# A graph layer with residual and norm: tile order of the first two units, ring depths and the place of the sums

### Which function is being tuned?

```python
def ref(feats, node_adj, edge_adj, node_weight, node_bias, edge_weight, edge_bias):
    pos = (node_adj > 0).astype(feats.dtype)
    neg = (node_adj < 0).astype(feats.dtype)
    node_support = jnp.concatenate([pos @ feats, neg @ feats], axis=1)
    node_output = node_support @ node_weight + node_bias
    edge_support = edge_adj @ feats
    edge_output = edge_support @ edge_weight + edge_bias
    return jax.nn.relu(node_output) + edge_output

x = _layernorm(x + ref(x, adj, adj, ...), axis=-1)   # x 8192x128, adj 8192x8192, f32
```

### What was edited?

The four tiles of each of the first two units now alternate between the two blocks, so that unit 0 uses x tiles 0 and 1 and unit 1 uses x tiles 2 and 3. There are seven raw slots instead of five. The sums of negatives are written over the raw slot itself instead of to a separate buffer, wait for the low split, and come four units behind the rounding; the last nine units' are taken in five instructions, four of them over two slots. x comes in pieces of four tiles instead of eight, with three staging slots of half the size. The parameters are loaded behind unit 9 (the tenth) instead of unit 5. The warm-up operand shares the place of `normed`. The host packs the first two units in the new order.

```diff
-RAW_RING = 5
+RAW_RING = 7
-X_RING = 2
+X_RING = 3
-NEG_LAG = 2
-X_PIECES = [P, P, 2 * P, 2 * P, 2 * P] + [8 * P] * 7
-X_BY_PIECE = (0, 2)
+X_PIECES = [P, P, 2 * P, 2 * P, 2 * P] + [4 * P] * 14
+X_BY_PIECE = (0, 1, 2)
+SUMS = [(g, g) for g in range(23)] + [(23, 24), (25, 26), (27, 27), (28, 29), (30, 31)]
+def sum_of(g):
+    return next(n for n, (g0, g1) in enumerate(SUMS) if g0 <= g <= g1)
+def sums_behind(g):
+    at = {(23, 24): 27, (25, 26): 28, (27, 27): 29, (28, 29): 30, (30, 31): 31}
+    return [n for n, span in enumerate(SUMS) if at.get(span, span[0] + 4) == g]
+def tiles_of(g, order):
+    if g < 2:
+        return [(t % 2, g * TILES // 2 + t // 2) for t in range(TILES)]
+    b, u = order[g]
+    return [(b, u * TILES + t) for t in range(TILES)]
+PARAMS_BEHIND = 9
...
             def load_unit(g):
                 if g >= RAW_RING:
-                    sp.wait_ge(lo_ready, through(g - RAW_RING))
-                    sp.wait_ge(negatives_added, g - RAW_RING + 1)
+                    sp.wait_ge(negatives_added, sum_of(g - RAW_RING) + 1)
...
-                if g == RAW_RING:
+                if g == PARAMS_BEHIND:
                     sp.dma_start(params_sb[:].rearrange("p n f -> p (n f)"), params).then_inc(params_loaded, 16)
...
-            def add_up_negatives(g):
-                if g >= 2:
-                    act.wait_ge(negatives_added, g - 1)
-                act.activation(relu_out[:, g % 2], raw[:, g % RAW_RING], ACT.Relu, scale=NEG_SCALE,
-                               accum_out=neg_sums[:, g:g + 1]).then_inc(negatives_added, 1)
+            def add_up_negatives(n):
+                g0, g1 = SUMS[n]
+                slots = raw[:, g0 % RAW_RING:g1 % RAW_RING + 1].rearrange("p g w -> p (g w)")
+                act.wait_ge(lo_ready, through(g1))
+                act.activation(slots, slots, ACT.Relu, scale=NEG_SCALE,
+                               accum_out=neg_sums[:, n:n + 1]).then_inc(negatives_added, 1)
...
-                if g >= NEG_LAG:
-                    add_up_negatives(g - NEG_LAG)
-            for g in range(ALL - NEG_LAG, ALL):
-                add_up_negatives(g)
+                for n in sums_behind(g):
+                    add_up_negatives(n)
...
             for g in range(SPLIT_FROM):
-                b, u = order[g]
                 for i, (t0, t1) in enumerate(pieces(g)):
+                    b, k = tiles_of(g, order)[t0]
                     pe.wait_ge(x_lo_ready, x_needed(g, t1 - 1))
                     pe.wait_ge(mask_ready, piece(g, i))
-                    times_mask(mask_ps[b], mask[:, g % MASK_RING], u, t0, t1)
+                    times_mask(mask_ps[b], mask[:, g % MASK_RING], t0, t1, k)
```

More of the change, by code:

```diff
@@ L71, in adj_resnorm @@
     OWN = BLOCKS * COLS // P * F
-    X_WIDE = OWN
-    X_UNITS = X_WIDE // (TILES * F)
     X_TOTAL = x.shape[0] // P
     LAST = BLOCKS - 1
-    assert SUBS * F == COLS and BLOCKS == 2 and X_UNITS == 2 and len(HEAD) <= RAW_RING
+    assert SUBS * F == COLS and BLOCKS == 2 and len(HEAD) <= RAW_RING
     HALF = SUBS // 2
@@ L97, in adj_resnorm @@
     x_pieces = list(zip(x_ends[:-1], x_ends[1:]))
-    X_HEAD = x_pieces.index((X_WIDE, 2 * X_WIDE))
+    X_HEAD = x_pieces.index((OWN, OWN + TILES * F))
     assert x_ends[-1] == X_TOTAL
-    x_first = [(order.index((0, c // (TILES * F))), c // F % TILES) for c, _ in x_pieces]
+    x_first = [next((g, t) for g in range(ALL) for t in range(TILES) if tiles_of(g, order)[t][1] == c // F)
+               for c, _ in x_pieces]
     def x_needed(g, t):
@@ L117, in adj_resnorm @@
         x_own = sbuf("x_own", [P, OWN], F32)
-        x_stage = sbuf("x_stage", [P, X_RING, X_WIDE], F32)
+        x_stage = sbuf("x_stage", [P, X_RING, TILES * F], F32)
         x_hi = sbuf("x_hi", [P, X_TOTAL], F32R)
@@ L124, in adj_resnorm @@
         mask = sbuf("mask", [P, MASK_RING, WIDE], F32R)
-        relu_out = sbuf("relu_out", [P, 2, WIDE], BF16)
-        neg_sums = sbuf("neg_sums", [P, ALL], F32)
+        neg_sums = sbuf("neg_sums", [P, len(SUMS)], F32)
         neg_total = sbuf("neg_total", [P, 1], F32)
         ones = sbuf("ones", [P, 1], F32)
-        warm = sbuf("warm", [P, COLS], BF16)
         none_negative = sbuf("none_negative", [1, 1], I32)
@@ L138, in adj_resnorm @@
         normed = sbuf("normed", [P, SUBS, F], F32)
+        warm = normed[:, 0:SUBS // 2].rearrange("p s f -> p (s f)").bitcast(BF16)
         stats = sbuf("stats", [P, SUBS, 6], F32)
@@ L199, in cols, with x_tile @@
             return slice(t0 * COLS, t1 * COLS)
-        def x_tile(xs, u, t):
-            k = u * TILES + t
+        def x_tile(xs, k):
             return xs[:, k * F:(k + 1) * F]
@@ L228, in arrivals @@
         def arrivals(g):
-            return 16 * (g // RAW_RING + (g % RAW_RING >= len(HEAD)))
+            halved = sum(n <= g and n % RAW_RING == g % RAW_RING for n in (ALL, ALL + UNITS))
+            return 16 * (g // RAW_RING + (g % RAW_RING >= len(HEAD)) + halved)
         def wait_unit(engine, g, i):
@@ L309, in _ @@
                     sp.wait_ge(mask_used, through(g - MASK_RING))
[L310 to L313, removed]
+                    b, u = divmod(k, UNITS)
+                    if u == 0:
+                        for half in range(2):
+                            sp.dma_start(raw[:, g % RAW_RING, cols(2 * half, 2 * half + 2)].rearrange("p (n w) -> p n w", n=2),
+                                         adj[half, 0].rearrange("(n b p w) -> b p n w", n=2, b=2, p=P)[b]).then_inc(
+                                raw_loaded[g % RAW_RING], 16)
+                    else:
+                        n = len(pieces(order.index((b, u))))
+                        sp.dma_start(raw[:, g % RAW_RING].rearrange("p (n w) -> p n w", n=n),
+                                     adj[b, u].rearrange("(n p w) -> p n w", n=n, p=P)).then_inc(
+                            raw_loaded[g % RAW_RING], 16)
                 for n, span in enumerate(again):
@@ L472, in normalise @@
                 last.then_inc(normed_ready, 1)
-            dve.memset(warm[:], 0.0).then_inc(warm_set, 1)
+            dve.memset(warm, 0.0).then_inc(warm_set, 1)
             for g in range(ALL):
@@ L504, in _ @@
             dve.tensor_copy(mask_support[:], mask_ps[LAST][:]).then_inc(mask_evicted, 1)
-            dve.wait_ge(negatives_added, ALL)
+            dve.wait_ge(negatives_added, len(SUMS))
             dve.reduce_sum(neg_total[:], neg_sums[:], AX.X).then_inc(summed_up, 1)
@@ L560, in _, with times_mask @@
         def _(pe):
-            def times_mask(into, mask_unit, u, t0, t1):
+            def times_mask(into, mask_unit, t0, t1, k0):
                 for t in range(t0, t1):
-                    first, last = (u, t) == (0, 0), (u, t) == (UNITS - 1, TILES - 1)
-                    pe.matmul(into[:], x_tile(x_hi, u, t), mask_unit[:, cols(t, t + 1)], start=first, stop=False)
-                    mm = pe.matmul(into[:], x_tile(x_lo, u, t), mask_unit[:, cols(t, t + 1)], start=False, stop=last)
+                    k = k0 + t - t0
+                    pe.matmul(into[:], x_tile(x_hi, k), mask_unit[:, cols(t, t + 1)], start=k == 0, stop=False)
+                    mm = pe.matmul(into[:], x_tile(x_lo, k), mask_unit[:, cols(t, t + 1)], start=False,
+                                   stop=k == UNITS * TILES - 1)
                 mm.then_inc(mask_used, 1)
             def times_adj(into, g, t0, t1, lo_due, s0=0, s1=SUBS, first=False, last=False):
-                u = order[g][1]
+                k = tiles_of(g, order)[t0][1] - t0
                 rows = slice(s0 * P, s1 * P)
@@ L573, in times_adj @@
                     hi = adj_hi[:, g % SPLIT_RING, cols(t, t + 1)][:, rows]
-                    pe.matmul(into[:, rows], x_tile(x_hi, u, t), hi, start=first and t == t0, stop=False)
-                    pe.matmul(into[:, rows], x_tile(x_lo, u, t), hi, start=False, stop=False)
+                    pe.matmul(into[:, rows], x_tile(x_hi, k + t), hi, start=first and t == t0, stop=False)
+                    pe.matmul(into[:, rows], x_tile(x_lo, k + t), hi, start=False, stop=False)
                 pe.wait_ge(lo_ready, lo_due)
@@ L578, in times_adj @@
                     lo = adj_lo[:, g % SPLIT_RING, cols(t, t + 1)][:, rows]
-                    mm = pe.matmul(into[:, rows], x_tile(x_hi, u, t), lo, start=False, stop=last and t == t1 - 1)
+                    mm = pe.matmul(into[:, rows], x_tile(x_hi, k + t), lo, start=False, stop=last and t == t1 - 1)
                 return mm
@@ L609, in _ @@
             for _ in range(WARM_UP):
-                pe.matmul(mask_ps[LAST][:], warm[:, 0:P], warm[:], start=True, stop=True)
+                pe.matmul(mask_ps[LAST][:], warm[:, 0:P], warm, start=True, stop=True)
             for g in range(SPLIT_FROM):
-                b, u = order[g]
                 for i, (t0, t1) in enumerate(pieces(g)):
+                    b, k = tiles_of(g, order)[t0]
                     pe.wait_ge(x_lo_ready, x_needed(g, t1 - 1))
```

(13 more changed lines are left out.)

### Where does the old version spend its time?

One profiled execution on the slowest core, in us unless ns is written; L12 is line 12 of the kernel. 1 busy time (PEld: TensorE's weight loads), 2 busy tenths in 40 slices (PEclk: granted clock), 3 DMA queues, 4 the chain that ended last, 5 costly groups with the idle time before them and its releaser, 6 DMA issues.

```text
span 162.0 us, 1985 instructions; the slowest of 8 cores (161.7 to 162.0 us)
## 1 busy us (share of the span) xinstructions
PE 156.0 (96%) x728; PEld 127.6 (79%) x728; DVE 133.7 (82%) x139; ACT 133.6 (82%) x126; POOL 0.8 (0%) x8
## 2 busy tenths in 40 slices
PE   7999999999999999999999999999999999999990
PEld 2668886888888888888888888888888888889980
DVE  1689899898999899999999987788877979983462
ACT  4566999999998999999999999889888099996100
POOL 1000000000000000000000000000000000000000
PEclk9999999999999999999999999999999999999999
DMA  7799999999999999999999888868878707200011
GB/s 105 236 313 346 343 341 334 255 304 329 271 309 296 317 290 335 312 322 307 318 319 313 279 243 316 275 229 202 251 239 259 243 20 233 91 0 0 4 34 36
DMA packets 8651, 38.75 MB, mean 239 GB/s; under 512 B 960, under 2 KB 1984, under 8 KB 5184
## 3 DMA queue, kind: packets, MB, share of 16 engines
q1 hardware_dynamic: 8352, 38.28, 74.9%
q10 hardware_dynamic: 288, 0.33, 0.7%
HBM read 38.08 MB, written 0.52 MB: 238 GB/s over the span
## 4 chain that ended last, share of the span: by engine, by line
PE 81%; DMA 5%; SPq 5%; DVE 3%; issue 2%; ACT 2%; DVEq 0%
PE mask_ps L564 16%; PE edge_ps L579 16%; PE edge_ps L575 16%; PE edge_ps L574 16%; PE mask_ps L565 16%; DMA raw<-adj 5%; SPq L279 3%; SPq L258 2%; PE node_out_ps L585 1%; ACT relu_out L338 1%; PE edge_out_ps L585 1%; DVE mask L409 1%; DVE x_lo L401 1%; ACT adj_hi L347 1%; DVE normed L466 0%
## 5 line engine op out<-in xcount | busy, mean ns | idle before, releaser
L416 DVE TENSOR_TENSOR adj_lo<-raw,adj_hi 128x2048 fp32r<-128x2048 f32 (+2 forms) x43 | 75.0, 1743 | 6.8 <-ACT adj_hi L347 6.6
L347 ACT ACTIVATE adj_hi<-raw 128x2048 fp32r<-128x2048 f32 (+2 forms) x43 | 63.4, 1478 | 8.6 <-DMA raw<-adj 5.6
L338 ACT ACTIVATE relu_out<-raw 128x2048 bf16<-128x2048 f32 x32 | 60.8, 1901 | 0.0
L574 PE MATMUL edge_ps<-adj_hi,x_hi 128*128 128x512 f32 (+1 forms) x140 | 51.3, 372 | 0.0
L575 PE MATMUL edge_ps<-adj_hi,x_lo 128*128 128x512 f32 (+1 forms) x140 | 51.2, 371 | 0.0
L564 PE MATMUL mask_ps<-mask,x_hi 128*128 128x512 f32 x128 | 50.5, 395 | 0.5 <-DVE mask L409 0.5
L565 PE MATMUL mask_ps<-mask,x_lo 128*128 128x512 f32 x128 | 49.9, 390 | 0.0
L409 DVE TENSOR_SCALAR mask<-raw 128x2048 fp32r<-128x2048 f32 (+2 forms) x43 | 40.9, 950 | 8.3 <-PE mask_ps L565 6.9
L579 PE MATMUL edge_ps<-adj_lo,x_hi 128*128 128x512 f32 (+1 forms) x140 | 36.6, 371 | 0.0
L574 PEld LDWEIGHTS edge_ps<-adj_hi,x_hi 128*128 128x128 f32 x140 | 26.4, 188 | 4.6
L575 PEld LDWEIGHTS edge_ps<-adj_hi,x_lo 128*128 128x128 f32 x140 | 26.4, 188 | 4.6
(11 more groups left out here) (37 smaller groups left out, 27.7 us busy)
## 6 DMA issues: line engine op xcount, KB each, us to landing
raw<-adj SPq DMA_DIRECT2D x27, 1024.0 KB, 7.1
x_stage<-x SPq DMA_DIRECT2D x7, 512.0 KB, 8.6
raw<-adj SPq DMA_DIRECT2D x11, 256.0 KB, 7.1
raw<-adj SPq DMA_DIRECT2D x4, 512.0 KB, 10.6
x_own<-x SPq DMA_DIRECT2D x3, 128.0 KB, 7.2
params_sb<-params SPq DMA_DIRECT2D x1, 320.0 KB, 8.6
raw<-adj ACTq DMA_DIRECT2D x1, 256.0 KB, 3.2
out<-normed SPq DMA_DIRECT2D x1, 256.0 KB, 2.3
```

What stands on the lines that cost most here:

```text
L338: act.activation(relu_out[:, g % 2], raw[:, g % RAW_RING], ACT.Relu, scale=NEG_SCALE, accum_out=neg_sums[:, g:g + 1]).then_inc(negatives_a ...
L347: act.activation(adj_hi[:, g % SPLIT_RING, span], raw[:, g % RAW_RING, span], ACT.Copy).then_inc(hi_ready, 1)
L416: dve.tensor_tensor(adj_lo[:, g % SPLIT_RING, span], raw[:, g % RAW_RING, span], adj_hi[:, g % SPLIT_RING, span].bitcast(F32), ALU.subtrac ...
L574: pe.matmul(into[:, rows], x_tile(x_hi, u, t), hi, start=first and t == t0, stop=False)
```

### How fast was the old version?

| | before |
|---|---|
| median of 3 runs | 164.19 us (164.06 to 164.48) |
| the profiled execution, its time | 163.79 us |
| its span, slowest core | 162.0 us (8 cores: 161.7 to 162.0) |
| TensorE busy | 156.0 us (96%) |
| VectorE, ScalarE busy | 133.7 us, 133.6 us |
| TensorE in the chain that ended last | 81% of the span |
| mean rate of the windows 8 to 12, 12 to 16, 16 to 20, 20 to 24 us | 312, 347, 338, 346 GB/s |
| L401, the low part of x, 1,024 columns | 1,219 ns each |

### Faster or slower?

Change in run time: -0.56%.

| | before | changed |
|---|---|---|
| median time | 164.47 us (164.06 to 165.17, 7 runs) | 163.39 us (163.13 to 164.3, 7 runs) |
| ratio | | 0.9944, 95% interval 0.9926 to 0.9963 |
| spans of the cores, profiled execution | 161.7 to 162.0 us | 160.9 to 162.5 us |

The account below looks back on a forecast made before the run. TensorE's matmuls were taken to set the end, with only the start losing time. Gains of 0.15 to 0.3 and 0.4 to 0.55 us sum to 0.55 to 0.85, with 0.1 us counted for the tail: 163.5 us, range 162.8 to 164.3.

Parts of the forecast that it names:

- Only the start can be won: Whole kernel: once TensorE runs, nothing else sets the end; about 1.8 us can be won in the first six units.
- Raw tiles ahead of x tiles: First units: one x tile per two raw tiles lands raw tiles two to four 0.2 to 0.4 us earlier; counted 0.15 to 0.3.
- the fifth unit's gain: Fifth unit's late start on TensorE: later sums and shorter x pieces bring its mask earlier, winning 0.4 to 0.55 us.
- The early sum holds back the fifth unit's mask: ScalarE's first sum, 1.90 us at 17.61, delays the fourth unit's rounding; VectorE idles 0.71 us and the fifth mask comes late.
- Over a microsecond at the mask: VectorE, fifth unit: sums four units behind and a 512-column x piece start its mask over a microsecond earlier.
- Seven slots keep transfers issued: Raw-tile transfers: seven slots keep them issued while the sums run four units behind; no gain of its own counted.
- The late last sums as the danger: Kernel's tail: last sums end 3 to 4 us later; 1.2 us on the tail would give 164.8 us; 0.1 us counted.

### Why the prediction held, and where one of its steps missed

The forecast was 163.5 us by 0.55 to 0.85 us of gain at the start of the kernel; measured were 163.39 us and 0.9 us by the ratio of 0.9944. The gain lies just above the range that was counted. That the time still came out so near is partly luck: the kernel before, over all its runs, took 164.47 us and not the 164.19 that the forecast started from. The main cause is the fifth unit's mask on VectorE. Before, it set when TensorE could begin that unit (25.37 us as the median of the cores), whatever came ahead of it; it now starts 1.3 us sooner, 23.22 us instead of 24.53, and TensorE begins unit 6 0.79 us sooner (33.88 us instead of 34.67). The part of the change that did most of it is the shorter x piece: put back to eight tiles, with all the rest of the change in place, the kernel took 164.11 us, 1.0001 of the kernel before, and the median span of a core was 161.7 us, against 161.8 before and 161.2 changed.

Point by point:

- **Only the start can be won.** Right. From unit 6 to the closing sum (the first matmul with the identity) TensorE needs 121.80 us before and 121.89 changed.
- **Raw tiles ahead of x tiles, 0.15 to 0.3 us at the first units.** The order makes units 1 to 3 start sooner, but alone it is worth nothing: put into the kernel before by itself it began unit 3 0.46 us sooner, unit 4 at 25.39 us as ever, and took 164.25 us (1.0002). Taken out of the changed kernel it costs 0.12 us at unit 6, a little less than was counted. The forecast added it to the fifth unit's gain; it counts only once that wait is gone.
- **The early sum holds back the fifth unit's mask.** This is the step that missed, in its weight: the forecast made ScalarE's first sum the cause of the wait, by VectorE's 0.71 us of idle, and named the x piece only beside it. The sum does hold the mask back: put back two units behind the rounding in the changed kernel, it moved the mask from 23.22 to 24.01 us. But the long x piece, put back, moved it to 24.15 us, and TensorE's unit 6 by 0.35 us where the sum moved it by 0.18. With the x piece alone on the kernel before, and its early sums in place, TensorE's units 3 and 4 lay 4.53 to 4.54 us apart on all cores: no wait left. The idle was no measure of the sum either: on core 1, where the 0.71 us were read, the low split behind it came 0.32 us sooner in the changed kernel, as VectorE still waited 0.40 us for the rounding of a tile just landed; as the median of the cores the sum alone, put back, moved that split by 0.94 us (19.58 to 20.52).
- **Over a microsecond at the mask.** Right in size: 1.3 us as the median, 0.84 us on core 1. TensorE gets less, since it then reaches the limit of its own matmuls.
- **Seven slots keep transfers issued.** No part of the sum, and not shown to matter. The x piece alone, with five slots and the parameters loaded ahead of unit 6, won 0.39 us at unit 6 as the median of the cores and nothing in time (164.51 us): on one core that raw unit landed at 34.0 us and TensorE idled 1.18 us. With the parameters moved behind the tenth unit, and still five slots, no core waited there, and the median span of a core fell from 161.6 to 161.2 us, as short as in the changed kernel (time 163.79 us). So the place of the parameters, which the forecast left out, is what let the gain through; seven slots without it were not tried.
- **The late last sums as the danger.** They end 2.9 us later on core 1 (151.45 instead of 148.55 us), close to the 3 to 4 us feared, and up to the closing sum cost at most 0.09 us of the 0.1 us allowed: the edge eviction right behind them, 151.36 us, is still in time, and VectorE still waits 0.26 us for TensorE's last edge matmul.

The price of the x piece can be read off any row: 1,219 ns for 1,024 columns on VectorE in the kernel before, 686 ns for 512 in the changed one. The Trainium skill, in "VectorE: DVE Perf Modes" under "The TRN2 errata — SBUF-src ops pay a fixed extra latency per instruction", gives (N+151)/0.96 ns for an fp32 add of two tensors; by it 512 columns are 691 ns and 1,024 are 1,224 ns, estimates that this trace meets within 1%. The x piece seems to act in a second way, by 256 KB less among the first transfers. With the long piece put back, ScalarE's rounding of unit 3, which waits for its raw tile on all eight cores of both kernels, starts at 18.91 us as the median instead of 18.48. With one profile of each, in which the cores lie between 18.1 and 19.7 us, this is a sign and not shown.

### What carries over to other kernels?

Where an engine's in-order work sets a later moment, all that is won ahead of that moment is handed back there; look for the latest such moment first and change what stands right in front of it. An idle stretch put down to one releaser does not measure what taking that releaser away will give: here 0.71 us of idle gave 0.32 us on the core where it was read, where a second condition, a tile landing, ended almost as late, and 0.94 us as the median of the cores. So read such a wait on all cores, and take the parts of a change out one at a time. And on a kernel timed by its slowest of eight cores, a gain on the median core counts only if no core loses it again to a late transfer; the spans of all cores in all executions show that better than one profile.

### What did the runs show that was not expected?

The fourteen warm-up matmuls start at 1.19 us on every core and take 4.56 to 5.98 us, so TensorE's first useful matmul begins anywhere from 5.40 to 6.78 us in the traces of the kernel before and the changed one. Before, this did not matter: unit 6 began between 34.50 and 34.75 us on all cores, the fifth unit's mask being later than any of it. In the changed kernel the cores spread from 33.41 to 34.84 us, and four of them run units 0 to 5 in 27.4 to 27.9 us against 27.2 us of matmuls. The granted clock of the stretch from 0 to 8 us reads 1.00 in the profile, the level of 2.4 GHz, but the warm-up matmuls have two paces. After 1.19 us of idle they follow each other by 427 ns, and then by 216 ns; these are the lower and the higher of the clock's two levels, 1.2 and 2.4 GHz. These are their lengths (shortest, median and longest, in ns) on the core that comes to its first useful matmul soonest, core 4 of the changed kernel, and on the one that comes to it last, core 5 of the kernel before:

```profile
L638 PE MATMUL mask_ps<-normed x14: 379/446/634, 1.2 to 5.4; 128*128 128x512 bf16 x14
...
L610 PE MATMUL mask_ps<-warm x14: 461/634/634, 1.2 to 6.7; 128*128 128x512 bf16 x14
```

The Trainium skill, in "TensorE: Matmul & The Clock Gate" under "What's actually happening", says that an array that has not been busy runs its first matmuls at 1.2 GHz and that how many these are varies from run to run. These traces agree: of the thirteen steps from one warm-up matmul to the next, six are at the long pace on the first of the two cores and all thirteen on the second.
